# Attend's round: another order of TensorE's work, and differences in eight slots computed in place

**Trace summary.** The page is one execution under the profiler, slowest core; times in us unless marked ns, Lnnn a source line. Parts: engine busy times, 40 slices in busy tenths (PEclk is TensorE's granted clock), DMA queues, the critical chain, the costliest instruction groups (busy, mean ns, idle before and its releaser), DMA issues. The chain is left out here.

```text
span 6180.0 us, 109357 instructions
## 1 busy us (share of the span) xinstructions
PE 4416.3 (71%) x20706; PEld 3137.1 (51%) x20707; DVE 3533.4 (57%) x11546; ACT 2403.5 (39%) x5908; POOL 3287.4 (53%) x3294
## 2 busy tenths in 40 slices
PE   1998666665666662666667999998555669888887
PEld 1888343343344441555555777776444535444444
DVE  4997255555555554666663333333566558777776
ACT  1999234333334433344333333332121124333333
POOL 2776432333445673633465223343746767777776
PEclk9999667676666665778788999999666689999998
DMA  4997323333333443444445444442656524444444
GB/s 83 322 330 280 91 76 95 92 99 92 98 107 105 113 120 86 137 127 131 129 124 140 124 126 129 126 132 82 133 119 134 110 71 131 117 115 114 111 108 102
DMA packets 905376, 781.99 MB, mean 127 GB/s; under 512 B 86768, under 2 KB 755469, under 8 KB 905070
## 3 DMA queue, kind: packets, MB, share of 16 engines
q1 hardware_dynamic: 795038, 568.31, 32.3%
q0 software_dynamic: 95200, 197.12, 12.7%
q10 hardware_dynamic: 14832, 13.51, 1.2%
HBM read 430.30 MB, written 359.82 MB: 128 GB/s over the span
## 5 line engine op out<-in xcount | busy, mean ns | idle before, releaser
L1524 POOL DMA_INDIRECT attend_side<-t_nodeq,const_qidx x392 | 408.9, 1043 | 837.0 <-DVE attend_z L1548 736.4
L873 PE MATMUL relate_pm<-relate_mk,const_Wrel 128*128 128x512 f32 x1616 | 766.5, 630 | 2.6 <-DVE relate_mk L779 2.6
L1392 POOL DMA_INDIRECT norm_ring<-t_h,const_gidx x391 | 390.7, 999 | 628.7 <-PE norm_sums L1445 461.2
L1392 POOL DMA_INDIRECT weigh_ring<-t_h,const_gidx x391 | 381.4, 976 | 461.4 <-PE weigh_sums L1445 261.0
L736 POOL DMA_INDIRECT relate_got<-t_state,relate_gi x416 | 498.3, 1198 | 146.6 <-issue 123.7
L779 DVE SCALAR_TENSOR_TENSOR relate_mk<-relate_marks,relate_ehT 128x512 f32<-128x512 uint8 x808 | 499.4, 686 | 121.3 <-ACT relate_ehT L836 107.9
L1392 POOL DMA_INDIRECT close_ring<-t_mix,const_gidx x391 | 396.6, 1014 | 299.7 <-PE close_sums L1445 113.0
L1631 PE MATMUL attend_degrees<-const_one,attend_pick 128*128 128x1 bf16 x784 | 162.6, 207 | 543.9 <-ACT attend_ring L1568 441.0
L1633 PE MATMUL attend_sums<-attend_ring,attend_pick 128*128 x1568 | 515.8, 492 | 0.0
L873 PEld LDWEIGHTS relate_pm<-relate_mk,const_Wrel 128*128 128x128 f32 x1616 | 321.8, 205 | 376.7 <-issue 298.0
L748 POOL DMA_INDIRECT t_sums<-relate_row,relate_si x392 | 443.8, 1132 | 124.1 <-issue 118.6
(11 more groups left out here) (296 smaller groups left out, 10212.8 us busy)
## 6 DMA issues: line engine op xcount, KB each, us to landing
t_node<-enter_hp SPq DMA_DIRECT2D x97, 512.0 KB
t_state<-close_xo SPq DMA_DIRECT2D x97, 260.0 KB
relate_x<-t_state SPq DMA_DIRECT2D x97, 260.0 KB
t_sums<-const_zeros SPq DMA_DIRECT2D x97, 258.0 KB
relate_ag<-t_sums SPq DMA_DIRECT2D x97, 258.0 KB
enter_x<-in_x_dram SPq DMA_DIRECT2D x97, 256.0 KB
t_xb<-enter_xb SPq DMA_DIRECT2D x97, 256.0 KB, 3.4
t_nodeq<-enter_hq SPq DMA_DIRECT2D x97, 256.0 KB
```

Of the source, the lines that this page charges most:

```text
L873: te.matmul(self.pm[g.half % len(self.pm)][:, :], self.c["Wrel"][:, r, :], self.mk[:, r % self.MK], start=r == 0, stop=r == self.R - 1).th ...
L1392: pl.indirect_dma_start(out=self.ring[:, (t % RING) * D:(t % RING + 1) * D], out_offset=None, in_=self.table[:, :], in_offset=bass.Indirec ...
L1524: pl.indirect_dma_start(out=self.side[:, t % (Q * self.SIDE) * D:(t % (Q * self.SIDE) + 1) * D], out_offset=None, in_=self.side_table[:, : ...
```

**Starting point.**

| | us |
|---|---|
| time, median of 3 runs | 6183.79 (6177.43 to 6189.37) |
| profiled execution: time | 6181.85 |
| its span | 6180.0 |
| PE busy | 4416.3 (71%) |
| DVE busy | 3533.4 (57%) |
| POOL busy | 3287.4 (53%) |
| ACT busy | 2403.5 (39%) |
| attend: first load of h issued to last store of h1 issued | 632.3 to 2472.5 |

**Computes.**

```python
h = relu(layernorm(x @ W1 + b1) * g1 + bt1)           # x here: relu of the layer's normalised input
h_src = h[row]                                        # row, col: the edges, sorted by col
ef = concatenate([h_src, h[col]], axis=1)
edge_weights = sigmoid(relu(ef @ We1 + be1) @ We2 + be2)[:, 0]
aggr = segment_sum(edge_weights[:, None] * h_src, col, num_segments=50000)
gate = sigmoid(concatenate([h, aggr], axis=-1) @ Wg + bg)
h_new = gate * aggr + (1.0 - gate) * h                # the kernel: gate * (aggr - h) + h
x = x + layernorm(h_new) * g2 + bt2
h = relu(layernorm(x))                                # the next layer's input
```

**Change tried.** In PE's body the transposes of h move from one round after the products to before the products of the same round; the transposes of the gate move one round back, to `t.at(3)`; hT has four slots instead of one. ACT copies hT at once after the scaled rows. The tile df goes: DVE computes gate * d and + h in d itself, which has eight slots instead of four, and the wait of DVE for y before it goes with it. What follows (mix, y, x, h1, r1) lies one round later, and the depth of the pipeline is 15 instead of 14. The scores' product is written back into z instead of z2. Besides, a fifth list of edge values ("ew") is no longer copied into the constant table by DVE in the setup phase; that part is cut here.

```diff
@@ -1493,7 +1494,6 @@
         self.ring = ph.sb("ring", [P, RING * 2 * D])
         self.side = ph.sb("side", [P, self.SIDE * Q * D])
         self.z = ph.sb("z", [P, Q, D])
-        self.z2 = ph.sb("z2", [P, Q, D])
         self.score = ph.sb("score", [P, Q])
         self.att = ph.sb("att", [P, Q])
         self.degrees = ph.ps("degrees", (P, GROUP))
@@ -1551,7 +1551,7 @@
         if not isinstance(k, int):
             dve.wait_ge(self.att_done, k)
         for q in range(Q):
-            last = dve.scalar_tensor_tensor(self.z2[:, q], self.z[:, q], 0.0, self.c["We2"][:, :], ALU.max, ALU.mult,
+            last = dve.scalar_tensor_tensor(self.z[:, q], self.z[:, q], 0.0, self.c["We2"][:, :], ALU.max, ALU.mult,
                                             accum_out=self.score[:, q:q + 1])
         last.then_inc(self.score_done, 1)
 
@@ -1743,12 +1743,11 @@
     with Phase(nc, "attend") as ph:
         m = Scored(ph, c, s["node0"], s["nodeq"])
         h = ph.sb("h", [P, 8, Q, D])
-        d = ph.sb("d", [P, 4, Q, D])
-        df = ph.sb("df", [P, 4, Q, D])
+        d = ph.sb("d", [P, 8, Q, D])
         xb = ph.sb("xb", [P, 4, Q, D])
         xo = ph.sb("xo", [P, 8, Q, D])
         h1 = ph.sb("h1", [P, 4, Q, D])
-        hT = ph.sb("hT", [P, Q * P])
+        hT = ph.sb("hT", [P, 4, Q * P])
         dT = ph.sb("dT", [P, Q * P])
         gT = ph.sb("gT", [P, Q * P])
         sums = ph.sb("bn", [P, Q, 6])
@@ -1766,7 +1765,7 @@
          x_done, scale1_done, h1_done, r1_done) = (ph.sem(n + "_done") for n in names)
         blanked = ph.sem("blanked")
         block = ph.block()
-        DEPTH = 14
+        DEPTH = 15
 
         @block.sync
         def _(sp):
@@ -1776,10 +1775,10 @@
                 if g := t.at(0):
                     ahead(sp, hn_done, g, 8)
                     h_loaded.load(sp, h, s["node0"][:, 0:D], g)
-                if g := t.at(6):
+                if g := t.at(7):
                     ahead(sp, x_done, g, 4)
                     x_loaded.load(sp, xb, s["xb"], g)
-                if g := t.at(14):
+                if g := t.at(15):
                     done(sp, h1_done, g)
                     done(sp, r1_done, g)
                     xo_stored.store(sp, s["r1"], xo, g)
@@ -1805,20 +1804,19 @@
             def body(t):
                 if g := t.at(0):
                     until(g)
-                if g := t.at(3):
-                    k = g.slot(4)
+                if g := t.at(4):
+                    k = g.slot(8)
                     done(dve, gt_done, g)
-                    ahead(dve, y_done, g, 4)
-                    dve.tensor_tensor(df[:, k], q4(pgt[:, :]), d[:, k], ALU.mult).then_inc(mix_done, 1)
+                    dve.tensor_tensor(d[:, k], q4(pgt[:, :]), d[:, k], ALU.mult).then_inc(mix_done, 1)
                     dve.drain()
-                    dve.tensor_tensor(df[:, k], df[:, k], h[:, g.slot(8)], ALU.add).then_inc(hn_done, 1)
+                    dve.tensor_tensor(d[:, k], d[:, k], h[:, k], ALU.add).then_inc(hn_done, 1)
                     dve.drain()
-                    row_statistics(dve, df, k, sums, mv[0])
-                if groups := t.four(2, 3):
+                    row_statistics(dve, d, k, sums, mv[0])
+                if groups := t.four(3, 4):
                     dve.drain()
                     ahead(dve, y_done, groups[0], 5)
-                    scales(0, ((t.h - 6) // 4) % 2).then_inc(scale0_done, 1)
-                if g := t.at(8):
+                    scales(0, ((t.h - 7) // 4) % 2).then_inc(scale0_done, 1)
+                if g := t.at(9):
                     k = g.slot(8)
                     done(dve, y_done, g)
                     dve.tensor_tensor(xo[:, k], xo[:, k], over_q(c["g2"], P), ALU.mult)
@@ -1827,11 +1825,11 @@
                     dve.tensor_tensor(xo[:, k], xo[:, k], xb[:, g.slot(4)], ALU.add).then_inc(x_done, 1)
                     dve.drain()
                     row_statistics(dve, xo, k, sums, mv[1])
-                if groups := t.four(3, 8):
+                if groups := t.four(0, 9):
                     dve.drain()
                     ahead(dve, h1_done, groups[0], 5)
-                    scales(1, ((t.h - 11) // 4) % 2).then_inc(scale1_done, 1)
-                if g := t.at(13):
+                    scales(1, ((t.h - 12) // 4) % 2).then_inc(scale1_done, 1)
+                if g := t.at(14):
                     k = g.slot(8)
                     done(dve, h1_done, g)
                     dve.tensor_tensor(xo[:, k], xo[:, k], h1[:, g.slot(4)], ALU.add).then_inc(r1_done, 1)
@@ -1854,20 +1852,18 @@
             def body(t):
                 if g := t.at(0):
                     until(g)
-                if g := t.at(7):
+                    done(act, ht_done, g)
+                    ahead(act, gate_done, g, 4)
+                    act.activation(hT[:, g.slot(4)], pT[:, :], ACT.Copy).then_inc(hT_done, 1)
+                if g := t.at(8):
                     act.wait_ge(scale0_done, g.turn(4) + 1)
                     xo_stored.drained(act, g)
-                    normed(xo[:, g.slot(8)], df[:, g.slot(4)], 0, g.slot(8) // 4, g.slot(4) * Q, 0,
+                    normed(xo[:, g.slot(8)], d[:, g.slot(8)], 0, g.slot(8) // 4, g.slot(4) * Q, 0,
                            ACT.Identity).then_inc(y_done, 1)
                 if g := t.at(0):
                     done(act, m.agg_done, g)
-                    ahead(act, mix_done, g, 4)
-                    ahead(act, dt_done, g, 4)
-                    act.activation(d[:, g.slot(4)], q4(m.bank(g)), ACT.Copy).then_inc(m.agg_moved, 1)
-                if g := t.at(1):
-                    done(act, ht_done, g)
-                    ahead(act, gate_done, g, 1)
-                    act.activation(hT[:, :], pT[:, :], ACT.Copy).then_inc(hT_done, 1)
+                    ahead(act, y_done, g, 8)
+                    act.activation(d[:, g.slot(8)], q4(m.bank(g)), ACT.Copy).then_inc(m.agg_moved, 1)
                 if g := t.at(2):
                     done(act, gate_done, g)
                     ahead(act, gt_done, g, 1)
@@ -1876,7 +1872,7 @@
                     done(act, dt_done, g)
                     ahead(act, gate_done, g, 1)
                     act.activation(dT[:, :], pT[:, :], ACT.Copy).then_inc(dT_done, 1)
-                if g := t.at(12):
+                if g := t.at(13):
                     act.wait_ge(scale1_done, g.turn(4) + 1)
                     h1_stored.drained(act, g)
                     normed(h1[:, g.slot(4)], xo[:, g.slot(8)], 0, g.slot(8) // 4, g.slot(4) * Q, 1,
@@ -1889,8 +1885,12 @@
 
             def body(t):
                 if g := t.at(0):
+                    h_loaded.landed(te, g)
+                    ahead(te, dT_done, g, 2)
+                    if isinstance(g.n, int) and g.n == 1:
+                        te.wait_ge(hT_done, 1)
+                    turned(te, pT, h, g.slot(8), c).then_inc(ht_done, 1)
                     until(g)
-                    h_loaded.landed(te, g)
                     if not (isinstance(g.n, int) and g.n == 0):
                         te.wait_ge(m.agg_moved, g.n)
 
@@ -1898,15 +1898,11 @@
                               start=False, stop=False, skip_group_check=True)
                     m.clear(te, Block(g.n + 3, g.i, g.k + 3)).then_inc(m.agg_done, 1)
                 if g := t.at(2):
-                    done(te, hT_done, g)
                     done(te, dT_done, g)
                     ahead(te, gT_done, g, 1)
-                    te.matmul(pg[:, :], c["Wg"][:, 0, :], hT[:, :], start=True, stop=False)
+                    te.matmul(pg[:, :], c["Wg"][:, 0, :], hT[:, g.slot(4)], start=True, stop=False)
                     te.matmul(pg[:, :], c["Wg"][:, 1, :], dT[:, :], start=False, stop=True).then_inc(gate_done, 1)
-                if g := t.at(1):
-                    ahead(te, dT_done, g, 1)
-                    turned(te, pT, h, g.slot(8), c).then_inc(ht_done, 1)
-                if g := t.at(2):
+                if g := t.at(3):
                     done(te, gT_done, g)
                     ahead(te, mix_done, g, 1)
                     for q in range(Q):
@@ -1914,8 +1910,11 @@
                     last.then_inc(gt_done, 1)
                 if g := t.at(1):
                     done(te, m.agg_moved, g)
-                    done(te, hT_done, g)
-                    turned(te, pT, d, g.slot(4), c).then_inc(dt_done, 1)
+                    if isinstance(g.n, int) and g.n == NG - 1:
+                        done(te, hT_done, g)
+                    else:
+                        te.wait_ge(hT_done, g.n + 2)
+                    turned(te, pT, d, g.slot(8), c).then_inc(dt_done, 1)
             laps(te, body, DEPTH, 10)
```

More of the change, by code:

```diff
@@ L222, in setup_phase @@
         least = ph.sb("least", [1, NB], I32)
-        lists = [ph.sb(n, [ones, GROUP]) for n in ("src", "dstf", "scat", "ew", "count")]
-        src, dstf, scat, ew, count = lists
+        lists = [ph.sb(n, [ones, GROUP]) for n in ("src", "dstf", "scat", "count")]
```

(14 more changed lines are left out.)

**After the run.** New time over old: 0.9857, so faster.

| | before | after |
|---|---|---|
| time, median of 4 runs each | 6186.58 us | 6096.59 us |
| range | 6177.43 to 6200.56 | 6093.44 to 6110.14 |
| ratio, 95% interval | | 0.9857 (0.9832 to 0.9881) |
| profiled execution: time | 6181.85 | 6093.44 |

A forecast was written before the change was run, and what follows sets the result against it. In attend, PE and ACT waiting for each other in turn were taken as the bound. 54 x 1.9 + 17 x 0.4 + 60 = 170 us, 230 over 98 rounds, less a fifth 183, gave 6000 us, between 5900 and 6110.

The forecast's parts named there:

- DVE's wait for the normalisation: In attend, eight slots remove DVE's 5.24 us wait before the mixed product; 60 us in the 1200 us window.
- the fifth that it took off everything: Over attend's 98 rounds, 230 us cut to 183, since an earlier PE meets ACT's other work sooner.
- The wait for the sigmoid: In attend, giving the sigmoid a whole round removes PE's 1.34 us wait before the gate's transposes.
- The transposes of h at the head of the round: In attend, 0.60 us of PE transposes move ahead of the products, into 4.06 us of waiting for scaled rows.
- The prediction's rival: In attend, h's transposes block PE until dT is copied, 0.95 us in each of 98 rounds; near 6275 us; slower 0.05.

The follow-up runs named there:

- both kernels with added drains: Empty drain instructions at the end of attend's DVE program: 169 in the changed kernel, 6043.33 us; 87 in the kernel before, 6174.16 us.
- the 169 drains: The changed kernel with 169 empty drain instructions added to DVE's program at the end of attend: 6043.33 us, 0.9770 of before.

**Why the prediction was half right.**

The kernel became 90 us faster because attend, the changed phase, became 131 us shorter, and because another phase, close, whose code was not changed, became 38 us longer. The runs below show the first by its parts and 31 of the 38 us.

**DVE's wait for the normalisation: right, somewhat too large.** The prediction held that with eight slots DVE need not wait until a block has been normalised, so that scores come in time, and gave it 60 us in a 1200 us window, 83 over the stage, 66 after the fifth that it took off everything. This part alone, put into the kernel before, made attend 59 us shorter (1840.7 to 1781.5) and the kernel 60 us faster (6184.13 to 6123.95).

**The wait for the sigmoid: right, too large.** PE's idle time before the gate's transposes fell from 129.7 to 8.8 us over attend, near the 1.34 us a round that were forecast. That is not all time won. By the prediction's own sum this wait was worth some 80 us (1.34 us in 54 of 71 rounds, over 98 rounds, less a fifth). With these transposes put back into the round of their matmuls, attend took 57 us more and the kernel 6141.38 us; the wait returned with 78.8 us only, PE waited 43 us less elsewhere, and 26 of the 57 us were busy time of PE that these runs do not explain.

**The transposes of h at the head of the round: this step failed.** The prediction had them moved "into the 4.06 us in which PE waits anyway", a gain of 0.6 us a round with products, some 36 of its 183 us. Those 4.06 us were named after the engine that came last, ACT, and were not free: within them PE was preparing the products as well (by the code, loading registers), which shows in the changed kernel as 3.6 us of idle time that nothing in the profile releases. Transposes put in front, and their 0.98 us wait for dT, are not hidden in it but pushed ahead of it: in the rounds shown, 4.06 us became 5.21. Over attend PE now waited 93 us before the transposes of h. The prediction's rival was this same wait; its 0.95 us a round was right, but the forecast did not carry it into rounds with products. With the transposes put behind the products, and nothing else altered, the kernel took 5967.62 us and attend 1587.2, 123 us less. Of these, 26 are PE's waits (those before the products grew by 54 again): that much the place at the head cost net, where 36 had been forecast as gain. Another 90 are busy time of PE, which no step of the prediction dealt with.

**The whole kernel: a term was missing.** The forecast counted attend alone and put every other phase at nothing. The change alters the length of DVE's program there (its depth of 15 gives one more lap of unrolled rounds), and with it the place at which the loops of all later phases lie. In close, which became 38 us longer, the instruction queue fetched 61 packets instead of 16, and DVE stood 4.0 to 4.3 us idle once in every lap of the loop, nine times. Moving DVE's later code alone, by empty instructions, switched this off in the changed kernel (close 668.5 to 637.7 us, 31 of the 38; the kernel 6043.33 us) and on in the kernel before (close 630.3 to 671.2 us). Neither the shorter constant table nor PE's program moved in these runs. TensorE's granted clock in close was lower after the change (0.59 against 0.66 in its second hundred microseconds), but it is not the cause: with the empty instructions it was lower still over the whole of close (0.62 against 0.64), and close was 31 us shorter.

The Trainium skill describes such a fetch on its page "Runtime: NRT & Kernel Launch", section "Instruction fetch mechanics": "A taken branch whose target isn't in the current 2-page window forces a DMA fetch of the target page before execution can continue". The traces agree in kind: in close and in weigh the extra packets and the gap once in a lap come and go together. In numbers they do not settle it. The same section of the Trainium skill gives blocks of 16 KiB or 256 instructions, and DVE's loop of close has 299 in the program as built, beginning at 84 (mod 256) before and at 171 after, so that by this estimate from the Trainium skill it would fit into two blocks at either place; the packets here are 0.50 MB / 61 = 8.2 KB. Nor does the place modulo 256 decide: DVE's loop of weigh begins at 33 both in the changed kernel (65 packets) and in the kernel before with the added instructions (19). Where the boundary lies was not measured.

Had close stayed at its 630 us, the gain would have been some 128 us (90 + 38). The rest of the miss lies in attend, where 131 us came of the 183: above all at the head of the round, and by smaller parts in the two waits that were put too high. The runs do not divide these 52 us exactly, since the waits give and take from one another.

**What to carry to other kernels.**

A wait in the profile names only the engine that came last; before work is moved into it, ask what the waiting engine itself does there unseen, such as loading registers for the next dynamic addresses, because work placed in front of that comes on top. A few waits at the same place with the releaser "issue" are the sign of it, and they stood in the profile before. After a change of unrolled length, compare every phase that was not changed, and look at the instruction queue's packets and at gaps that recur once in a lap: a loop's place in the program moved unchanged phases here by up to 41 us. The gaps cost time where the engine that stands idle holds up the phase, and need not elsewhere, as relate below shows. A stage's gain and the kernel's gain are two numbers, and both should be read.

**What was not expected of the hardware.**

The transposes of h behind the products brought 123 us in attend, where the waits explain 26. Another 90 go with TensorE's clock: in that order the same matmuls took 1025 us instead of 1115, and while one ran the granted clock was 0.685 on average instead of 0.650. Of the subtraction's 196 matmuls, those wholly at the 1.2 GHz level took 1061 ns and the fastest at the 2.4 GHz level 592; 138 were at the lower level in the changed kernel and 70 in this order. The mean over the whole of attend (0.68 and 0.71) would mislead: with the gate's transposes put back it was 0.70, and the matmuls took longer, 1141 us, since there more of PE's idle time lay at the higher level (while a matmul ran it was 0.65). Two rounds of PE's timeline, first of the changed kernel, then of the one with the transposes behind the products, show what went before:

```profile
1395.12 0.18 PE L1631 MATMUL attend_degrees<-const_one,attend_pick 128*128 128x1 bf16 x1 [3.59 <-issue]
...
1400.33 1.91 PE L1897 MATMUL attend_sums<-attend_h,const_minus 128*128 128x512 f32 x2
```

```profile
1393.16 0.18 PE L1631 MATMUL attend_degrees<-const_one,attend_pick 128*128 128x1 bf16 x1 [4.25 <-ACT attend_ring L1568]
...
1398.37 1.06 PE L1699 MATMUL attend_pT<-const_ident,attend_h 128*128 128x128 f32 x4
1399.22 1.15 PE L1897 MATMUL attend_sums<-attend_h,const_minus 128*128 128x512 f32 x2
```

In both PE has worked without a break since the products; in the second the transposes stand in that unbroken stretch, the subtraction comes later in it, and it is the quick one. The granted clock stood at its lower level from 1392.48 to 1402.72 us in the first, past the subtraction, and from 1392.63 to 1399.46 in the second. Why it rises there in some rounds and not in others was not taken apart.

Weigh, too, changed with the place of DVE's code: 777.4 us with 64 instruction packets, 748.7 with 19.

Relate went the other way. In both kernels with added drains it lost 16 to 18 us, although the drains switched fetching on there: 124 instruction packets instead of 24 or 25. DVE's waits in relate show it, first in the changed kernel, then with the 169 drains added:

```profile
DVE relate_gi L756 <- DMA relate_got<-t_state,relate_gi: 124.6, 65, 8.1
...
DVE relate_gi L756 <- issue: 39.3, 20, 4.4
```

```profile
DVE relate_gi L756 <- issue: 177.3, 24, 10.5
DVE relate_gi L756 <- DMA relate_got<-t_state,relate_gi: 40.0, 24, 8.2
```

DVE stood idle for 177 us with the releaser "issue", up to 10.5 us at a time, largely in place of waits for gathered rows and for ACT. So packets and gaps alone do not say what they cost. Why the phase became shorter was not found.
